# Splitting the copies of the gram's banks of the second tile between ScalarE and VectorE

**Trace summary.** The page is one execution under the profiler, slowest core; times in us unless marked ns, Lnnn a source line. Parts: engine busy times, 40 slices in busy tenths (PEclk is TensorE's granted clock), DMA queues, the critical chain, the costliest instruction groups (busy, mean ns, idle before and its releaser), DMA issues.

```text
span 400.3 us, 10842 instructions
## 1 busy us (share of the span) xinstructions
PE 351.4 (88%) x4362; PEld 329.7 (82%) x4362; DVE 268.6 (67%) x769; ACT 222.1 (55%) x588; POOL 245.4 (61%) x260
## 2 busy tenths in 40 slices
PE   0785669989999999989999899989999899999876
PEld 0775669888899889888899889888898889899765
DVE  2999887668656777577756777587756676573232
ACT  3255366625774356634875357724775367724872
POOL 5777247777777777777777777777777577000000
PEclk9989999999999999999999999999999999999999
DMA  7977754333443344333343334333343243000000
GB/s 192 321 235 234 149 75 106 79 85 80 83 99 80 81 94 96 79 78 82 87 104 81 79 96 92 84 67 85 85 107 80 66 87 81 9 0 2 4 0 2
DMA packets 27507, 36.32 MB, mean 91 GB/s; under 512 B 8505, under 2 KB 21441, under 8 KB 27457
## 3 DMA queue, kind: packets, MB, share of 16 engines
q1 hardware_dynamic: 17984, 17.70, 18.4%
q0 software_dynamic: 8192, 16.79, 17.3%
q10 hardware_dynamic: 1280, 1.13, 0.9%
HBM read 35.59 MB, written 0.01 MB: 89 GB/s over the span
## 4 chain that ended last, share of the span: by engine, by line
PE 51%; ACT 22%; DVE 20%; issue 5%; DMA 1%; SPq 0%; DVEq 0%
PE bank_E L368 20%; DVE onehot L689 12%; ACT shared L596 10%; PE bank_G L405 9%; ACT shared L580 4%; PE bank_T L387 4%; DVE table_lo L773 3%; PE bank_H L421 3%; ACT h1T_hi L619 3%; PE bank_H L456 2%; ACT shared L577 2%; PE bank_H L387 2%; PE bank_H L478 2%; DVE shared L742 2%; PE bank_G L478 2%
## 5 line engine op out<-in xcount | busy, mean ns | idle before, releaser
L350 POOL DMA_INDIRECT E<-in_tbl,idx x256 | 245.2, 958 | 93.9 <-issue 76.6
L689 DVE TENSOR_SCALAR onehot<-rows,vid 128x256 fp32r<-128x256 int32 x640 | 198.3, 383 | 38.5 <-PE bank_E L368 30.4
L368 PE MATMUL bank_E<-onehot,table_hi 128*128 128x256 f32 x640 | 164.6, 295 | 28.5 <-DVE table_lo L773 21.2
L368 PE MATMUL bank_E<-onehot,table_lo 128*128 128x256 f32 x640 | 159.0, 286 | 0.0
L368 PEld LDWEIGHTS bank_E<-onehot,table_hi 128*128 128x128 f32 x640 | 124.6, 195 | 33.1 <-DVE table_lo L773 22.7
L368 PEld LDWEIGHTS bank_E<-onehot,table_lo 128*128 128x128 f32 x640 | 125.0, 195 | 0.0
L564 ACT ACTIVATE ET<-bank_E 128x512 f32<-128x512 f32 x40 | 32.7, 817 | 80.1 <-PE bank_E L368 79.9
L405 PE MATMUL bank_G<-ET 128*53 128x52 f32 x2048 | 60.2, 214 | 9.3 <-ACT shared L580 4.5
L405 PEld LDWEIGHTS bank_G<-ET 128*53 128x53 f32 x2048 | 54.6, 129 | 15.9 <-ACT shared L580 8.9
L580 ACT ACTIVATE shared<-bank_G 26x208 f32<-26x208 f32 x128 | 42.7, 334 | 2.8
L596 ACT ACTIVATE shared<-bank_T 64x104 f32<-64x104 f32 (+7 forms) x120 | 27.6, 230 | 9.2 <-PE bank_T L431 7.8
(11 more groups left out here) (74 smaller groups left out, 369.9 us busy)
## 6 DMA issues: line engine op xcount, KB each, us to landing
rows<-in_rows SPq DMA_DIRECT2D x80, 128.0 KB
shared<-in_tbl SPq DMA_DIRECT2D x10, 512.0 KB, 4.7
E<-in_tbl,idx POOLq DMA_INDIRECT x256
dense<-in_dense SPq DMA_DIRECT2D x8, 128.0 KB
E<-in_w1p ACTq DMA_DIRECT2D x1, 768.0 KB, 8.1
shared<-in_w SPq DMA_DIRECT2D x1, 512.0 KB, 3.9
E<-in_w1a ACTq DMA_DIRECT2D x1, 256.0 KB, 10.4
shared<-in_w1b SPq DMA_DIRECT2D x1, 256.0 KB, 2.6
```

The costliest lines, as they stand in the source:

```text
L350: pool.indirect_dma_start(out=E[:, tile % ETILES, table, :], out_offset=None, in_=gathered_tables[table], in_offset=bass.IndirectOffsetOnA ...
L368: last = nc.tensor.matmul(bank[bank_of(("PICK", g, unit))][:, half * GROUP:(half + 1) * GROUP], part[:, k, c * D:(c + 1) * D], onehot[:, n ...
L689: last = nc.vector.tensor_scalar(onehot[:, n % RING, c, :], rows_sb[n % ROWRING][:, :], vid[:, c:c + 1], None, op0=ALU.is_equal)
```

**Timings so far.**

| what | before |
|---|---|
| time, median of 3 runs | 402.22 us (401.76 to 403.7) |
| profiled execution, its own time | 402.16 us |
| span of its trace | 400.3 us |
| PE busy | 351.4 us (88%) |
| DVE busy | 268.6 us (67%) |
| ACT busy | 222.1 us (55%) |
| granted TensorE clock, mean | 0.995 |
| 26-row gram copies, L580 on ACT | 128, 42.7 us busy, 334 ns each |
| all-row gram copies, L577 on ACT | 64, 22.0 us busy, 343 ns each |

**Reference program.**

```python
e = jnp.stack([tbl_0[ids[:, 0]], ..., tbl_25[ids[:, 25]]], axis=1)
sd = jnp.einsum('bfd,bd->bf', e, dense)
ss = jnp.einsum('bfd,bgd->bfg', e, e)
pairs = ss[:, iu, ju]                       # triu_indices(26, k=1)
z = jnp.concatenate([dense, sd, pairs], axis=1)
h = jnp.concatenate([z, dense], axis=1)
h = jnp.maximum(h @ W_top1 + b_top1, 0.0)
h = jnp.maximum(h @ W_top2 + b_top2, 0.0)
y = h @ W_top3
```

**Patch.** For units 4 to 7 of each group ACT does only the copy of all rows, and DVE does the two copies of 26 rows, after it has seen that ACT's copy is done. DVE's four pairs of copies stand in its program after the one-hot of table 2 of the next group and ahead of `xT_lo` and of the one-hots of tables 3, 4 and 5. Nothing else is changed.

```diff
--- before.py
+++ after.py
@@ -575,6 +575,9 @@
                     wait_full(act, "G", g, u)
 
                     nc.scalar.activation(out, src[:, 1, :, :], ACT.Copy).then_inc(block_copied, 1)
+                    if u >= GUNITS // 2:
+
+                        continue
                     act.wait_ge(block_copied, GUNITS * g + u + 1)
                     for r0 in (0, TILE_COLS):
                         last = nc.scalar.activation(out[r0:r0 + NF, :, :], src[r0:r0 + NF, 0, :, :], ACT.Copy)
@@ -695,6 +698,16 @@
                 wait_full(dve, "T", g, u)
                 nc.vector.tensor_copy(et_slots(u), t_rows(g, u)).then_inc(bank_empty[bank_of(("T", g, u))], 1)
 
+            def copy_first_samples(g, u):
+
+                b = bank_of(("G", g, u))
+                src = bank[b][0:ROWS, 0:UNIT_P * PAIR * NF].rearrange("m (k j f) -> m j f k", k=UNIT_P, j=PAIR)
+                dve.wait_ge(block_copied, GUNITS * g + u + 1)
+                for r0 in (0, TILE_COLS):
+                    last = nc.vector.tensor_copy(G[r0:r0 + NF, :, UNIT_P * u:UNIT_P * (u + 1)],
+                                                 src[r0:r0 + NF, 0, :, :])
+                last.then_inc(bank_empty[b], 1)
+
             def group(g, more):
                 ahead = g + 2 < NGROUP
 
@@ -707,6 +720,8 @@
                 for run in DVE_RUNS:
                     copy_rows(g, run)
                 onehots([2])
+                for u in range(GUNITS // 2, GUNITS):
+                    copy_first_samples(g, u)
 
                 dve.wait_ge(x_hi_ready, g + 1)
                 nc.vector.tensor_tensor(xT_lo[:, :].rearrange("d (j p) -> d j p", j=NJ),
```

**After the run.** Run time went up by 0.77%.

| what | before | after |
|---|---|---|
| time, median | 402.22 us (7 runs) | 405.41 us (7 runs, 404.93 to 407.15) |
| ratio to before | | 1.0077 (95% interval 1.0052 to 1.0103) |
| profiled execution, its own time | 402.16 us | 405.25 us |
| span of its trace | 400.3 us | 403.4 us |
| DVE busy | 268.6 us (67%) | 292.0 us (72%) |

The kernel became slower by 3.2 us, or 0.8%. In the kernel after, L583, L692 and L727 are the lines that were L580, L689 and L712 before, and L707 is DVE's new copy of 26 rows. These are lines of the page after, the groups of ACT's all-row copies, ACT's 26-row copies and DVE's; the numbers behind the count are busy us and mean ns of one, and then idle time of the engine just before.

A forecast was written before the change was run, and what follows sets the result against it. It took the second tile's gram in middle groups to be bound by ACT emptying its two banks. Sum: 402.2 - 1.0 (middle groups) + 1.7 (last group) = 402.9 us, range 401.3 to 404.6.

The forecast's parts named there:

- The price of the last group: Last group, between gram and layer 1: ACT's copy (0.34), DVE's pair (0.74) and xT_lo (0.63) stand between them, 1.7 us lost.
- The size of DVE's copy: A 208-element copy on DVE, estimated between its copies of 512 and of 72 elements: about 0.37 us, 0.74 a pair.
- The one way to a slower kernel: DVE's pairs take 0.9 us, xT_lo is 0.3 us late in seven middle groups, no gain at the banks: 406.2 us.
- the gain in the middle groups: Second tile's gram: of the 0.21 us wait for a bank 0.1 to 0.2 goes, seven times, about 1.0 us.
- `xT_lo` just in time: Middle groups: xT_lo, behind unit 7's copies, ends about 202.85; layer 1's dense part wants it at 203.03 less the gain.
- TensorE ran without a gap everywhere else around: Middle group, around the second tile's gram: apart from the 0.21 us wait for an L580 copy, TensorE runs on without gaps.
- DVE was free just in time: Middle group, start of DVE's copies: DVE is free at 198.19, just in time for unit 4.

**Why the prediction was wrong.**

The prediction said 402.9 us, within 0.5% of before, made up of 1.0 us gained in the middle groups and 1.7 us lost in the last one; measured were 405.41 us, 1.0077 of before.

**Main cause of the measured loss.** DVE's program puts its eight copies of a group ahead of `xT_lo`, an input of the dense part of layer 1. In the last group TensorE has no pick between the gram and the dense part, so it waits 2.1 us for `xT_lo`, and the dense part starts 1.90 us later relative to the gram. That is shown: with the last group left as it was before the change the kernel took 403.03 us beside 402.45 us of before (a ratio of 1.0007, with an interval that includes 1), and with all copies on DVE and only `xT_lo` moved ahead of them in the last group 403.22 us (1.0013, with 1 in its interval too). DVE idled 2.27 us ahead of its first copy there, waiting for ACT's all-row copy, although `xT_hi`, the input of `xT_lo`, was done 1.06 us before that copy could start (378.22 against 379.28). An instruction of 0.61 us that was ready did not pass the one that waited. The Trainium skill, "Perfetto Trace Analysis", in the part on the Tensor Engine instruction, says that VectorE, ScalarE and GpSimd take their instructions strictly in order. This trace agrees, with those 1.06 us.

**The price of the last group was nearly right.** The prediction lined up ACT's all-row copy, DVE's pair and `xT_lo` there and came to 1.7 us; the wait was 2.1 us, and 1.90 us were lost, as the gram gained 0.20 us in that group too. What the sum left out are the steps between the engines, such as the 0.23 us from the end of `xT_lo` (383.67) to TensorE's first weight load (383.90).

**The size of DVE's copy was right.** It was put at about 0.37 us, between a copy of 512 elements and one of 72; measured were 367 ns. By a table of the Trainium skill, "VectorE: DVE Perf Modes", in the section on the TRN2 errata, a copy of 208 elements from PSUM takes 120 + 208 cycles at 0.96 GHz, an estimate of 342 ns; the trace says 367 ns. The one way to a slower kernel that the prediction named needed pairs of 0.9 us; a pair took about 0.77 us, so the loss did not come that way.

**The step that failed: the gain in the middle groups.** The prediction booked 1.0 us, 0.1 to 0.2 us in each of seven groups; nothing of it came through (the last group's gram started 0.13 us later than before). The gram did gain, by 0.22 us: from its first weight load to that of the pick behind it took 10.69 us (190.09 to 200.78), and 10.91 us before (190.21 to 201.12). The prediction also called `xT_lo` just in time, at 202.85 for a TensorE that wanted it at 203.03 less the gain, and put the step from DVE to TensorE at nothing. `xT_lo` ended even earlier, at 202.70, but with the step of 0.23 us this put the dense part at 202.93, and the gain was gone: the gram started 0.12 us earlier than before there, the dense part 0.10 us. A path that is "just in time" for the old schedule is the limit of the new one. That `xT_lo` was what held the gain back is shown by the kernel that moves it between DVE's pairs in every group: there the dense part came 12.59 us behind the group's gram instead of 12.84, and the time was 0.9972 of before (0.9960 to 0.9985). Even there about half of the gain was given back further on, at a one-hot that TensorE waits for (1.42 us instead of 1.31).

The prediction also said that TensorE ran without a gap everywhere else around. It did not: the third unit of the second tile waited 0.50 us for its bank before, and 0.57 us after, since that bank is now emptied by ACT's copy and DVE's pair one after the other. And DVE was free just in time for the copies in the middle groups, but 0.60 us late in the first.

**The term that was missing: the clock.** In the profiled execution 1.02 us more were lost in layer 1 of the last group, where TensorE was granted half of its clock; the 126x256 matmuls of one form took 389 ns on average instead of 308. Ahead of the fall TensorE's weight loads had stood idle for 2.17 us and then for 1.65 us, since in this group no picks fill its waits. Before the change the clock stayed full through the last group, whose longest wait was 1.70 us. Why it falls there in one kernel and not in another stays open. It isn't the wait for `xT_lo` alone: with 16 added matmuls in that wait the low clock still came, and it came as well in the kernel with `xT_lo` between DVE's pairs, where nothing waits for it. It did not come in the last group's work in the traces of the kernel with the last group left unchanged and of the one with `xT_lo` ahead of the copies in that group alone.

The times of the single executions, by the mean granted clock of each, point to the same two losses. The two executions after the change at 0.995 and 0.996 took 404.95 and 404.93 us; of the kernel before, beside the experiments, 15 executions at the same clocks took 401.77 to 403.95 us, 402.9 us on average. That difference of 2.1 us is near the 1.90 us of the wait. The other five after the change, at 0.987 to 0.992, took 405.25 to 407.15 us, about 1 us more on average. So about 1 us goes with the clock in most of the executions after the change; but the two with the highest clock, too, lay above the 404.6 us at which the predicted range ended. The Trainium skill, "TensorE: Matmul & The Clock Gate", in Part 1, says that the number of slow matmuls at a kernel's start varies from run to run of one kernel, because what watches the engine's activity runs free of the kernel's start. The executions here vary too: the mean granted clock of one and the same kernel was 0.987 to 0.996 after the change, and 0.991 to 1.000 before. The 1.02 us are therefore measured for one execution, and no fixed price of the change.

The terms that were measured sum up for the profiled execution: 0.13 us by the start of the last group, 1.90 us for `xT_lo`, 1.02 us for the clock, which is 3.05 of 3.1 us of span. Set against the prediction's terms, the missing gain is 1.1 us of its error, the last group's wait 0.2 us, and the clock 1.0 us.

**What to carry to other kernels.**

When work moves to another engine, look at what stands behind it in that engine's program, not only at whether the engine has idle time: here 23 us of copies cost nothing that could be measured on a DVE that is busy for 72%, and one instruction of 0.6 us that they pushed back cost 1.9 us. Price the first and the last pass of a loop by themselves, since what hides a delay in the middle (a pick of 1.9 us here) can be missing there. And when a gain and a wait that is "just in time" meet in the same stage, book the smaller of the gain and the slack that the late input leaves, with the step between the engines in it.

**What the runs showed of the hardware.**

A 26x208 copy from PSUM in fp32 took 334 ns on ACT and 367 ns on DVE, and two pairs ran on DVE in 1.53 us, so that the engines are nearly a match for it. From the end of `xT_lo` on DVE to the first weight load that waited for it, 0.23 us passed, in the middle group and in the last; from the end of DVE's pair of copies to the gram's weight load that waited for it, only 0.06 us (380.02 to 380.08 in the last group). The step from DVE to TensorE is thus not one number for all waits. In one execution TensorE's clock fell to half in the last group although TensorE had been given work in one of its long waits there, so filling one wait with matmuls was no sure cure.
